# Attention: the scores of one exponential issued together, and a context transposed between the values of later segments

### What is the reference?

```python
q, k, v = x @ Wq + bq, x @ Wk + bk, x @ Wv + bv       # 16 heads of 64
q, k = rope(q), rope(k)                               # interleaved rotary embedding
ctx = softmax(q @ k.T / sqrt(64)) @ v                 # all 8,192 positions, no mask
x = layernorm(x + ctx)
xr = mu_r * x + (1 - mu_r) * x_prev                   # x_prev: shifted by one position
xk = mu_k * x + (1 - mu_k) * x_prev
x = layernorm(x + sigmoid(xr @ W_r) * (square(relu(xk @ W_k)) @ W_v))
```

### Which lines change?

The loop over units becomes a loop over the groups that one exponential reads (two units, three units, two, ...). TensorE issues all scores of a group, then the slot of side work if the group's last unit has one, then the values of the units that lie five units back. The values of a segment start no earlier than two groups after the last values of the segment before it; those held back are then issued in that one group. The two value matmuls of each unit are ordered so that the first one lies on the rows that the group's last score did not use. The transposes of a context move from the segment right behind it to the one after: they get the first slot after the last values of a segment, and take the context of the segment before that one. VectorE's order follows the same groups.

```diff
-    sums = [m for m in range(2 * cfg.NQT) if hp > 0 or m > 0]
+    sums = [(gaps[m], m) for m in range(2 * cfg.NQT) if hp > 0 or m > 1]
+    if hp == cfg.HP - 1:
+        sums.append((gaps[-1] + 4, 2 * cfg.NQT))
...
-        if sums and slots[t] >= 2 * cfg.KT * 2 * sums[0] + LAG + LATE + 1:
-            use = ("T", sums.pop(0), 1)
+        if sums and t >= sums[0][0]:
+            use = ("T", sums.pop(0)[1], 1)
...
+    def last_values(seg):
+        u = seg * KC + KC - 1 + LAG
+        return GROUP_OF[u] if u < NU else len(GROUPS)
+
+    def gaps(hp):
+        return [0 if hp == 0 and m == 0 else
+                min(t for t, u in enumerate(SLOTS[hp])
+                    if GROUP_OF[hp * UPH + u] > last_values(hp * 2 * NQT + m - 1))
+                for m in range(2 * NQT)]
...
-        return [seg * KC + w + LAG + (max(0, LATE - w // 3) if seg > 0 else 0) for w in range(KC)]
...
+    VALUES = [[] for _ in range(len(GROUPS) + 1)]
+    for v in range(NU):
+        seg = v // KC
+        g = GROUP_OF[v + LAG] if v + LAG < NU else len(GROUPS)
+        VALUES[max(g, last_values(seg - 1) + 2) if seg > 0 else g].append(v)
...
-            def values(u):
+            def values(u, last):
...
-                for half in ((1, 0), (0, 1))[u % 2]:
+                for half in (1 - last, last):
...
-            for u in range(NU + LAG):
-                if u < NU:
-                    scores(u)
-                if slot_at(u) is not None and slot_at(u)[1] in PLAN[u // UPH]:
+            for g, (u, k) in enumerate(GROUPS):
+                for m in range(u, u + k):
+                    scores(m)
+                if slot_of(g) is not None and slot_of(g)[1] in PLAN[u // UPH]:
...
-                        r = ctx_transposes(hp * 2 * NQT + i - 1)
+                        r = ctx_transposes(hp * 2 * NQT + i - 2)
...
-                for v in VALUES.get(u, []):
-                    values(v)
+                for v in VALUES[g]:
+                    values(v, (u + k - 1) % 2)
...
-                if u > KC and u % KC == LAG - 1:
-                    sum_ctx(u // KC - 1)
+                if g == last_values(seg):
+                    sum_ctx(seg)
+                    seg += 1
```

More of the change, by code:

```diff
@@ L51, with side_work @@
 LAG = 5
-LATE = 5
-def side_work(hp, cfg, slots):
+def side_work(hp, cfg, slots, gaps):
     stream = []
@@ L604, in build_program, with slot_of @@
              for hp in range(HP)]
-    PLAN = [side_work(hp, cfg, SLOTS[hp]) for hp in range(HP)]
-    def slot_at(u):
+    def last_values(seg):
[6 more added lines that the diff above has]
+                for m in range(2 * NQT)]
+    PLAN = [side_work(hp, cfg, SLOTS[hp], gaps(hp)) for hp in range(HP)]
+    def slot_of(g):
+        u = GROUPS[g][0] + GROUPS[g][1] - 1
         hp = u // UPH
-        if hp < HP and u - hp * UPH in SLOTS[hp]:
+        if u - hp * UPH in SLOTS[hp]:
             return hp, SLOTS[hp].index(u - hp * UPH)
         return None
-    def value_steps(seg):
-        return [seg * KC + w + LAG + (max(0, LATE - w // 3) if seg > 0 else 0) for w in range(KC)]
[L618 to L621, removed]
+    VALUES = [[] for _ in range(len(GROUPS) + 1)]
[3 more added lines that the diff above has]
+        VALUES[max(g, last_values(seg - 1) + 2) if seg > 0 else g].append(v)
     def v_at(c):
@@ L799, in _ @@
                     elif kind == "T":
-                        seg = hp * 2 * NQT + i - 1
+                        seg = hp * 2 * NQT + i - 2
                         if seg % 2 == 1:
@@ L929, in _ @@
             pe.wait_ge(a_wv1, 16)
-            for u in range(NU + LAG):
-                if u < NU:
-                    scores(u)
-                if slot_at(u) is not None and slot_at(u)[1] in PLAN[u // UPH]:
-                    hp, t = slot_at(u)
+            for g, (u, k) in enumerate(GROUPS):
+                for m in range(u, u + k):
+                    scores(m)
+                if slot_of(g) is not None and slot_of(g)[1] in PLAN[u // UPH]:
+                    hp, t = slot_of(g)
                     kind, i, part, parts = PLAN[hp][t]
@@ L952, in _ @@
                         juse += 1
-                for v in VALUES.get(u, []):
-                    values(v)
+                for v in VALUES[g]:
+                    values(v, (u + k - 1) % 2)
+            for v in VALUES[len(GROUPS)]:
+                values(v, (NU - 1) % 2)
             take_j()
@@ L1061, in read_bank @@
                 elif kind == "T":
-                    normalize(hp * 2 * NQT + i - 1)
+                    normalize(hp * 2 * NQT + i - 2)
             def products(hp, kind, i):
@@ L1090, in _ @@
             juse = 0
-            for u in range(NU + LAG):
-                if slot_at(u) is not None:
-                    hp, t = slot_at(u)
+            seg = 0
+            for g in range(len(GROUPS)):
+                if slot_of(g) is not None:
+                    hp, t = slot_of(g)
                     kind, i = last_part(hp, t - 2)
@@ L1108, in _ @@
                             read_bank(hp, kind, i)
-                if u > KC and u % KC == LAG - 1:
-                    sum_ctx(u // KC - 1)
+                if g == last_values(seg):
+                    sum_ctx(seg)
+                    seg += 1
+            sum_ctx(NSEG - 1)
             dve.wait_ge(b_jfull, juse + 1)
```

### Where does the old version spend its time?

The page is one execution under the profiler, slowest core; times in us unless marked ns, Lnnn a source line. Parts: engine busy times, 40 slices in busy tenths (PEclk is TensorE's granted clock), DMA queues, the critical chain, the costliest instruction groups (busy, mean ns, idle before and its releaser), DMA issues. The chain is left out here.

```text
span 2936.9 us, 53158 instructions; the slowest of 8 cores (2918.0 to 2936.9 us)
## 1 busy us (share of the span) xinstructions
PE 2504.4 (85%) x17032; PEld 1241.1 (42%) x17032; DVE 990.2 (34%) x2279; ACT 2290.9 (78%) x1964; POOL 408.3 (14%) x405
## 2 busy tenths in 40 slices
PE   5888888899999999999989888988898778763887
PEld 2334433444444444444444444444444434332333
DVE  3543323233434333333333323332333100004563
ACT  3447777888888888888888888888888888874443
POOL 1110111000110011000100100011001000005563
PEclk9989999999999999999999999999999999986999
DMA  7965466222232232122323232232232100004211
GB/s 190 277 182 121 128 157 157 84 69 98 101 100 71 98 101 69 70 83 101 111 96 109 98 69 82 103 115 58 87 108 84 33 5 5 5 6 142 86 58 58
DMA packets 79211, 277.19 MB, mean 94 GB/s; under 512 B 24564, under 2 KB 26868, under 8 KB 57718
## 3 DMA queue, kind: packets, MB, share of 16 engines
q1 hardware_dynamic: 48246, 223.26, 21.9%
q0 software_dynamic: 30720, 50.54, 9.2%
HBM read 256.80 MB, written 46.34 MB: 103 GB/s over the span
## 5 line engine op out<-in xcount | busy, mean ns | idle before, releaser
L967 ACT ACTIVATE pt_sb<-ps_s,mhat_sb 128x1024 bf16<-128x1024 f32 (+1 forms) x1643 | 2081.2, 1322 | 340.3 <-PE ps_s L821 338.0
L821 PE MATMUL ps_s<-qd,kd 64*128 64x512 bf16 x4096 | 1381.0, 379 | 242.9 <-ACT pt_sb L967 238.0
L838 PE MATMUL ps_y<-pt_sb,v_sb 64*65 64x512 bf16 x4096 | 1335.4, 387 | 1.0 <-ACT pt_sb L967 0.9
L838 PE MATMUL ps_x<-pt_sb,v_sb 64*65 64x512 bf16 x4096 | 1335.7, 388 | 0.0
L821 PEld LDWEIGHTS ps_s<-qd,kd 64*128 64x128 bf16 x4096 | 384.3, 94 | 585.7 <-issue 497.5
L838 PEld LDWEIGHTS ps_y<-pt_sb,v_sb 64*65 64x65 bf16 x4096 | 428.9, 106 | 206.0 <-issue 101.7
L838 PEld LDWEIGHTS ps_x<-pt_sb,v_sb 64*65 64x65 bf16 x4096 | 429.3, 106 | 190.5 <-issue 97.5
L775 POOL TENSOR_TENSOR ksq<-kpre 128x512 bf16<-128x512 bf16 x112 | 116.4, 1042 | 1424.5 <-DVEq L1012 740.9
L1010 DVE TENSOR_SCALAR kpre<-ps_j,bk_sb 128x512 bf16<-128x512 f32 x112 | 84.0, 750 | 588.5 <-PE ps_j L863 588.4
L863 PE MATMUL ps_j<-xb,wk_sb 128*128 128x512 bf16 x896 | 235.6, 386 | 39.2 <-DMA xb<-x_t 31.7
L986 DVE COPY ctxT<-ps_x 65x512 f32<-65x512 f32 x64 | 44.0, 687 | 437.2 <-PE ps_x L838 372.8
(11 more groups left out here) (143 smaller groups left out, 1604.0 us busy)
## 6 DMA issues: line engine op xcount, KB each, us to landing
xb<-xT_spill SPq DMA_DIRECT2D x96, 1024.0 KB, 5.5
xf<-x_t SPq DMA_DIRECT2D x32, 1024.0 KB, 11.1
cs_sb<-cs SPq DMA_DIRECT2D x128, 256.0 KB, 2.9
xb<-x_t POOLq DMA_DIRECT2D x16, 1024.0 KB, 11.4
xT_spill<-xb SPq DMA_DIRECT2D x16, 1024.0 KB, 7.3
v_sb<-v_spill SPq DMA_DIRECT2D x6, 2080.0 KB, 8.9
v_spill<-vsb POOLq DMA_DIRECT2D x16, 520.0 KB, 5.3
ctx_spill<-ctxn POOLq DMA_DIRECT2D x32, 256.0 KB, 2.8
```

Of the source, the lines that this page charges most:

```text
L821: pe.matmul(ps_s[:, bank * 512:(bank + 1) * 512], kd[hp % 2][h][row:row + 64, (w // 2) * 128:(w // 2 + 1) * 128], qd[hp % 2][h][row:row + ...
L838: r = pe.matmul((ps_x, ps_y)[half][0:65, :], v4[half * 64:half * 64 + 64, hp % 2, v_at(c), h * 65:h * 65 + 65], pt_sb[half * 64:half * 64 ...
L967: act.activation(pt_sb[:, (u % 15) * 512:(u % 15 + k) * 512], ps_s[:, (u % 5) * 512:(u % 5 + k) * 512], AF.Exp, bias=mhat_sb[:, hp:hp + 1] ...
```

### How fast was the old version?

| | before |
|---|---|
| time, median of 3 runs | 2939.84 us (2937.34 to 3122.68) |
| the profiled execution, its time | 2938.72 us |
| its span on the slowest core | 2936.9 us (cores: 2918.0 to 2936.9) |
| PE busy | 2504.4 us, 85% of the span |
| ACT busy | 2290.9 us, 78% |
| exponentials (L967) | 2081.2 us busy in 1,643 instructions, 340.3 us idle before them, 338.0 of it released by a score matmul |
| score matmuls (L821) | 1381.0 us busy in 4,096 instructions, 242.9 us idle before them, 238.0 of it released by an exponential |
| DVE, POOL busy | 990.2 us, 408.3 us |

### What did the forecast say?

A chain of waits, not TensorE's load, was taken to set the 2.85 us pair. Phase B's gain, 410 x 0.15 + 410 x 0.25 = 164 us, with boundaries counted as nothing, gave 2776 us, between 2705 and 2865.

### Faster or slower?

The kernel now needs 4.9% less time.

| | before | after |
|---|---|---|
| time, median | 2939.05 us (4 runs) | 2796.3 us (4 runs, 2790.61 to 2933.08) |
| ratio | | 0.951, 95% interval 0.9479 to 0.954 |
| the profiled execution, its time | 2938.72 us | 2791.92 us |
| its span on the slowest core | 2936.9 us | 2790.1 us |
| first exponential to the end of the last (phase B) | 2425.5 us | 2279.1 us |

The kernel is 143 us faster. Phase B, by the start and end times of the exponentials in the two traces, is 146.4 us shorter, of the 146.8 us between the two profiled executions, so the whole gain lies there. The highest run of either kernel (3122.68 and 2933.08 us) is a disturbed execution, which the medians count and the ratio leaves out.

What follows compares the result with a forecast made beforehand.

Steps and rivals of the forecast that it cites:

- A chain of waits sets the pace, not TensorE's load: Pairs of exponentials in phase B: 2.85 us each whether TensorE is 97% or 87% busy, so a chain of waits sets it.
- The third score comes 0.42 us earlier, more than the 0.26 us idled: Scores before a three-unit exponential: the third starts 0.22 us after the first, not 0.64; ScalarE had idled 0.26 us.
- In the first four head pairs, where nearly every slot is filled, a pair gains 0.15 us: First four head pairs, PE 97% busy: TensorE becomes the limit, so 0.15 us a pair is counted, over 410 pairs.
- In the last four, where fewer are, it gains 0.25 us: Last four head pairs of phase B: 0.25 us a pair is counted, over 410 pairs.
- How many pairs are of which kind: Phase B: about 819 pairs, counted as 410 at 0.15 us and 410 at 0.25 us.
- The segment boundaries cancel out: At 64 segment starts, held-back values may cost up to 70 us; the old order loses some 75 us there too; nothing counted.
- The way to the other side: TensorE already the limit, late value batches stall ScalarE: no gain, 70 us paid, 3010 us; slower by over 2%: chance 0.04.
- Phases A and C don't change: Phases other than B: no change in time expected.

### Why was the prediction right, and where its terms were off?

The time went the way and nearly the distance that was forecast: 164 us less predicted, 143 us less measured (2939.05 to 2796.3 us, ratio 0.951), within the range given. The main cause is the one it named: in the old order the value matmuls of two units stood between the three scores that one exponential waits for, so ScalarE idled for TensorE in every pair of exponentials (one of three units and one of two) while TensorE idled for ScalarE. With the scores issued together and the treatment of the segment boundaries left as it was, the kernel took 2790.7 us (0.9487 of the time before), as little as with the whole change. Below, a full pair is one whose slot of side work holds half a projection (408 of 818), an empty one has nothing in its slot.

- **A chain of waits sets the pace, not TensorE's load.** Right. The chain runs from one exponential of three units to the next: 1.54 us for the exponential, 0.14 until the first score starts, 1.02 for the three scores with the values between them, 0.10 until the next exponential, together the 2.80 us that an empty pair takes. With two of the four matmuls of every projection slot left out, the old order gained only 25 us (2915.18 us), and its pairs stayed at 2.80 us. The clue in the profile before was that the pair took the same 2.85 us in a stretch with TensorE 97% busy and in one with 87%, and that both engines idled for one another.
- **The third score comes 0.42 us earlier, more than the 0.26 us idled.** Right. The three scores now take 0.59 to 0.62 us from the first's start to the third's end instead of 1.02, and the wait is gone wherever TensorE has time.
- **In the first four head pairs, where nearly every slot is filled, a pair gains 0.15 us (410 x 0.15 = 61.5 us).** Too much, and the term that was mis-sized: these head pairs gained 41.9 us, 0.10 us a pair. The 20 us between the two are the whole distance from the forecast of 164 us to the 146 us that the attention phase lost. In them 288 of the 410 pairs are full, and the 408 full pairs of the whole phase went from 2.87 to 2.81 us, 0.06 us each (23 us in all). There TensorE is the limit, without a gap: 0.96 us for the four matmuls on all rows and 1.85 us for 15 on half of them make 2.81 us. The prediction read "97% busy" and said that TensorE becomes the limit, but did not add up what one pair needs; the old order had run within 0.06 us of that. With two of the four matmuls left out, the new order fell by 149 us to 2647.35 us and its pairs to 2.44 us, which is ScalarE's own pace, so it was the load of the slot that set the limit.
- **In the last four, where fewer are, it gains 0.25 us (410 x 0.25 = 102.5 us).** Right as a sum: these gained 104.5 us, 0.255 a pair. The prediction gave no working for the 0.25, and no kind of pair gains it (0.06 us with half a projection in the slot, 0.34 with little or nothing, 0.39 with a context's transposes), so the closeness is partly luck: 120 full pairs gained 9.5 us, and the other 289 gained 95. In the whole phase the 280 pairs with little or nothing in the slot gave 96 of the 146 us, and an empty one went from 2.80 to 2.44 us (0.37 before rounding). The idle time in it was read rightly at 0.26 us. What was left out is that two exponentials without a gap overlap: in the kernel after, one of three units that starts right behind another overlaps it by 0.11 us (the median of 311), so that a wait in front of it costs its own length and the overlap as well, 0.26 + 0.11 = 0.37 us. The Trainium skill states such an overlap (ScalarE: Activation LUTs, section What ACT_TABLE_LOAD costs): activations that follow directly overlap by about 93 ns. The trace agrees in kind and has 110 ns there, and 102 before an exponential of two units.
- **How many pairs are of which kind.** The sum took half of the pairs at either gain, by head pairs. By slots it is 408 full, 280 nearly empty and 130 others, because slots with transposes, norms and boundary work are spread over all head pairs. By their sums the full ones gave 23 us, the nearly empty ones 96, the 63 with the transposes of a context 25 (202.3 to 177.6 us), and the other 67 gave 2.
- **The segment boundaries cancel out.** The prediction set a cost of up to 70 us for the values held back against some 75 us (0.09 a pair) that the old order loses at such places. Right as a sum, and partly by luck. The new boundaries alone, in the old order, took 2938.86 us (0.9985, interval 0.9964 to 1.0006), and the old boundaries under the new order cost nothing (2790.7 against 2796.3 us, with intervals that overlap). But the 0.09 us a pair were mostly not at the boundaries: of the 59 us that ScalarE idled beyond 0.26 us a pair between 600 and 2400 us, the full pairs hold 33 and those with the transposes 17. The pairs with transposes took 3.24 us on average before, 2.83 after, 2.68 with the grouping and the old boundaries, and 3.05 with the new boundaries alone, so the grouping does not need the move of the transposes to gain there.
- **The way to the other side** was that TensorE is already the true limit everywhere. It is, within 0.06 us, in half of the pairs; it was far from it in the other half, and the late batch of values cost nothing that shows.
- **Phases A and C don't change.** Right: outside the attention phase the profiled executions spent 511.4 us before and 511.0 after.

The new order of the two value matmuls of a unit plays no part: with the old one put back the kernel took 2794.58 us against 2796.3.

### What carries over to other kernels?

When two engines idle for one another in the same period, the period belongs to a chain, and what is issued inside the chain lengthens the period though neither engine is full (here by 0.40 us of 2.80): issue the work that the other engine waits for together and first, and the work that nobody waits for behind it. Before counting the gain, add up for each kind of period what the chain, shortened, and each engine need (here 2.41 us for the chain, 2.44 for ScalarE, and 2.81 for TensorE where the slot holds half a projection), since the longest of them is the new period and the kinds gain very differently. After that, moving load off TensorE is worth six times what it was in the old order (149 us against 25).

### What did the runs show of the hardware?

- An exponential that starts right behind another overlaps it by 0.10 to 0.11 us, so a wait in front of it costs that much more than the idle time that the profile shows. In the kernel before 873 exponentials started so, in the kernel after 1,098, and the busy time of the group fell with it by 22.7 us at nearly the same mean duration.
- Matmuls on different halves of TensorE's rows need not start in the order of the program. A value matmul into `ps_x` reads the lower half of the rows, one into `ps_y` the upper half, and the scores alternate. In the kernel before, the program's order behind the slot below is y, x, score (lower half), x, y, score (upper half). In the timeline the second y starts beside the first score, 0.22 us ahead of the x that precedes it in the program:

```profile
1503.37 0.40 PE L838 MATMUL ps_y<-pt_sb,v_sb 64*65 64x512 bf16 x1
...
1503.38 0.40 PE L838 MATMUL ps_x<-pt_sb,v_sb 64*65 64x512 bf16 x1
...
1503.61 0.38 PE L838 MATMUL ps_y<-pt_sb,v_sb 64*65 64x512 bf16 x1
1503.62 0.38 PE L821 MATMUL ps_s<-qd,kd 64*128 64x512 bf16 x1
...
1503.83 0.38 PE L838 MATMUL ps_x<-pt_sb,v_sb 64*65 64x512 bf16 x1
1503.83 0.38 PE L821 MATMUL ps_s<-qd,kd 64*128 64x512 bf16 x1
```

  Each half keeps its own order: by the order of kernel.py, none of the 6,144 score and value matmuls of a half starts before its predecessor on that half, and they are never less than 0.214 us apart. Between the halves the order is open: in 2,805 of the 4,096 units the second value matmul of the program started first, in 1,400 of them by more than 0.1 us. In the kernel after, which puts the free half first, it happened in none, and yet with the old order put back the time was the same (2794.58 against 2796.3 us), which fits: each half gets the same matmuls either way. The Trainium skill has it otherwise (TensorE: Matmul & The Clock Gate, section The mechanism): matmuls start and end in program order. This trace's starts differ from that, and the measurement decides; what in the hardware does it was not tried.
- Going from matmuls on half the rows to matmuls on all of them and back is not free. At 0.215 us for one matmul on all rows or for two on the halves, a full pair (4 and 7.5 of those) would take 2.47 us; it took 2.81. The starts around 399 such slots in the kernel after, by their medians, divide the 0.34 us: the first matmul on all rows starts 0.31 us after the last on half of them (0.09 more than 0.215), the first on half the rows 0.97 us after the first of four on all (0.11 more than 0.86), the next on that half 0.24 us later (0.03 more), and the odd one of the 15 leaves one half idle for 0.11.
